# Last router tiles of an attention-plus-experts kernel: another order of the shared expert's first blocks, and another split of their products among the engines

## What was changed

The diff acts on the loop over the last tiles.

- TensorE: the gate matmuls of an early block stood between `stage_router` and `stage_xf`, and its up matmuls behind `stage_rank`. Now router, transposition, count and rank come first, and gate and up matmuls follow together.
- ScalarE: it made tanh, a copy of the gate, 0.5 tanh + 0.5 and a copy of up. Now it makes tanh and a copy of up scaled by 0.5; the order of `hot`, `softmax`, `stage_xf` and `norm2` changes too, and `softmax` stands between tanh and copy.
- VectorE: a new step makes (tanh + 1) * gate, reading the gate from PSUM.
- GpSimd: of two products in a block one is left.

```diff
 # GpSimd, early(n)
-                pool.wait_ge(g_out, n + 1)
-                pool.tensor_tensor(th, th, g, ALU.mult).then_inc(half_done, 1)
-                pool.wait_ge(half_done, n + 1)
+                pool.wait_ge(gs_ready, n + 1)
                 pool.wait_ge(u_out, n + 1)
-                pool.tensor_tensor(hs[0:rows_of, m, :], th, u, ALU.mult).then_inc(hs_early, 1)
+                pool.tensor_tensor(hs[0:rows_of, m, :], gs, us, ALU.mult).then_inc(hs_early, 1)
...
 # VectorE
+            def early(n):
+                rows_of = min(P, FS - n % FM * P)
+                th = SG[n % 2][0:rows_of, 0, :]
+                dve.wait_ge(th_ready, n + 1)
+                dve.scalar_tensor_tensor(th, th, 1.0, G[0:rows_of, :], ALU.add, ALU.mult).then_inc(gs_ready, 1)
...
             for u in range(LEFT, B):
-                run((rank_of_choice, u), (choose, u + 1), (ranks, u), (gates_of, u + 1), (largest, u + 2),
-                    (best_experts, u + 2), (rank_onehot, u))
+                run((rank_of_choice, u), (choose, u + 1))
+                if 1 <= u - LEFT <= EARLY:
+                    early(u - LEFT - 1)
+                run((ranks, u), (gates_of, u + 1), (largest, u + 2), (best_experts, u + 2), (rank_onehot, u))
...
 # ScalarE, early(n)
-                act.activation(th, G[0:rows_of, :], ACT.Tanh, scale=0.5).then_inc(th_ready, 1)
-                act.activation(g, G[0:rows_of, :], ACT.Copy).then_inc(g_emptied, 1)
-                act.wait_ge(th_ready, n + 1)
-                act.activation(th, th, ACT.Identity, scale=0.5, bias=half[0:rows_of, 0:1]).then_inc(g_out, 1)
+                act.activation(SG[n % 2][0:rows_of, 0, :], G[0:rows_of, :], ACT.Tanh, scale=0.5).then_inc(th_ready, 1)
+            def early_up(n):
                 act.wait_ge(u_done, n + 1)
-                act.activation(u, U[0:rows_of, :], ACT.Copy).then_inc(u_out, 1)
+                act.activation(SG[n % 2][0:rows_of, 1, :], U[0:rows_of, :], ACT.Copy, scale=0.5).then_inc(u_out, 1)
...
             softmax(LEFT + 1)
+            norm2((LEFT + 3) // GB, (LEFT + 3) % GB)
             for u in range(LEFT, B):
-                hot(u)
-                if u == LEFT:
-                    norm2((u + 3) // GB, (u + 3) % GB)
-                if u + 2 < B:
-                    softmax(u + 2)
                 if u + 3 < B:
                     stage_xf(u + 3, u + 3)
                 if u + 4 < B:
                     norm2((u + 4) // GB, u % GB)
+                hot(u)
                 if u - LEFT < EARLY:
                     early(u - LEFT)
+                if u + 2 < B:
+                    softmax(u + 2)
+                if u - LEFT < EARLY:
+                    early_up(u - LEFT)
...
 # TensorE, gate_or_up
                 elif k == 0 and n > 0:
-                    pe.wait_ge(g_emptied if unit == "g" else u_out, n)
+                    pe.wait_ge(gs_ready if unit == "g" else u_out, n)
...
             for u in range(LEFT, B):
                 n = u - LEFT
-                run((stage_router, u + 2),)
-                if n < EARLY:
-                    if n == 0:
-                        pe.wait_ge(x2_done, GB * (GROUPS - 1))
-                    for k in range(2):
-                        gate_or_up("g", n, k)
-                run((stage_xf, u + 3))
+                run((stage_router, u + 2), (stage_xf, u + 3))
                 if u < B - 1:
                     run((stage_count, u), (stage_rank, u + 1))
                 else:
                     pe.wait_ge(rank_used, B)
                     run((stage_table, u - 1), (stage_table, u))
                 if n < EARLY:
-                    for k in range(2):
-                        gate_or_up("u", n, k)
+                    if n == 0:
+                        pe.wait_ge(x2_done, GB * (GROUPS - 1))
+                    for unit in ("g", "u"):
+                        for k in range(2):
+                            gate_or_up(unit, n, k)
```

More of the change, by code:

```diff
@@ L81, in build @@
         spare = sb("spare", [P, 1])
-        half = sb("half", [P, 1])
         blank = sb("blank", [P, ROW])
@@ L138, in build @@
         ye = prod[:, :, :, :].rearrange("p r a c -> p r (a c)")[:, :, 0:L]
-        qT_rest = qT[:, :, :, :].rearrange("p g a c -> p (g a c)")[:, XR * ROW:XR * ROW + 3 * FN].rearrange(
+        qT_rest = qT[:, :, :, :].rearrange("p g a c -> p (g a c)")[:, XR * ROW:XR * ROW + 2 * FN].rearrange(
             "p (r c) -> p r c", c=FN)
-        prod_rows = prod[:, 0:3, :, :].rearrange("p r a c -> p r (a c)")
+        prod_rows = prod[:, 0:2, :, :].rearrange("p r a c -> p r (a c)")
         SG = (qT_rest, prod_rows)
@@ L191, in build @@
         ln1_scale, ln2_scale = sem("ln1_scale"), sem("ln2_scale")
-        g_done, u_done, th_ready, g_emptied, g_out, u_out, half_done, hs_early, silu_ready, hs_ready, z_done, z_added = [sem(n) for n in (
-            "shared_gate_done", "shared_up_done", "shared_tanh_ready", "shared_gate_emptied", "shared_gate_out", "shared_up_out", "shared_half", "shared_act_early",
+        g_done, u_done, th_ready, gs_ready, u_out, hs_early, silu_ready, hs_ready, z_done, z_added = [sem(n) for n in (
+            "shared_gate_done", "shared_up_done", "shared_tanh_ready", "shared_gate_ready", "shared_up_out", "shared_act_early",
             "shared_silu_ready", "shared_act_ready", "shared_down_done", "shared_added")]
@@ L338, in _ @@
             pool.memset(halfneg[:, :], -0.5).then_inc(s_const, 1)
-            pool.memset(half[:, :], 0.5).then_inc(s_const, 1)
             pool.memset(anti[:, :], 0.0).then_inc(s_const, 1)
@@ L344, in _ @@
             pool.memset(rows[:, :, :], 0.0).then_inc(s_const, 1)
-            pool.wait_ge(s_const, 7)
+            pool.wait_ge(s_const, 6)
             pool.affine_select(out=anti[:, :], in_=anti[:, :], compare_op=ALU.not_equal, fill=1.0,
@@ L405, in early @@
                 rows_of = min(P, FS - m * P)
-                th, g, u = SG[n % 2][0:rows_of, 0, :], SG[n % 2][0:rows_of, 1, :], SG[n % 2][0:rows_of, 2, :]
+                gs, us = SG[n % 2][0:rows_of, 0, :], SG[n % 2][0:rows_of, 1, :]
                 hs, _ = hs_of(n)
-                pool.wait_ge(g_out, n + 1)
-                pool.tensor_tensor(th, th, g, ALU.mult).then_inc(half_done, 1)
-                pool.wait_ge(half_done, n + 1)
+                pool.wait_ge(gs_ready, n + 1)
                 pool.wait_ge(u_out, n + 1)
-                pool.tensor_tensor(hs[0:rows_of, m, :], th, u, ALU.mult).then_inc(hs_early, 1)
+                pool.tensor_tensor(hs[0:rows_of, m, :], gs, us, ALU.mult).then_inc(hs_early, 1)
             def scale2(g):
@@ L850, in early @@
                 else:
-                    act.wait_ge(s_const, 7)
                     act.wait_ge(red_done, sums(H * GROUPS, False))
                     act.wait_ge(pool_red_done, sums(H * GROUPS, True))
-                act.activation(th, G[0:rows_of, :], ACT.Tanh, scale=0.5).then_inc(th_ready, 1)
-                act.activation(g, G[0:rows_of, :], ACT.Copy).then_inc(g_emptied, 1)
-                act.wait_ge(th_ready, n + 1)
-                act.activation(th, th, ACT.Identity, scale=0.5, bias=half[0:rows_of, 0:1]).then_inc(g_out, 1)
+                act.activation(SG[n % 2][0:rows_of, 0, :], G[0:rows_of, :], ACT.Tanh, scale=0.5).then_inc(th_ready, 1)
+            def early_up(n):
+                rows_of = min(P, FS - n % FM * P)
                 act.wait_ge(u_done, n + 1)
-                act.activation(u, U[0:rows_of, :], ACT.Copy).then_inc(u_out, 1)
+                act.activation(SG[n % 2][0:rows_of, 1, :], U[0:rows_of, :], ACT.Copy, scale=0.5).then_inc(u_out, 1)
             def silu_shared(n):
```

## What the kernel has to compute

```python
x = x + xattn(ctx, ctx, layernorm(x), taps, D, 8)      # 16 x 128 tokens of 256
xf = layernorm(x)                                      # 2048 tokens
scores = softmax(xf @ gate_w.T)                        # 64 experts
gate_vals, idx = top_k(scores, 6)
# pos: running count of each expert's choices, token after token; capacity 128
xe = xpad[buf]                                         # buf[expert, pos] = token
h = silu(xe @ w1.T) * (xe @ w3.T)                      # routed experts, inner 176
routed = sum over the 6 choices of gate * (h @ w2.T)
z = (silu(xf @ sw1.T) * (xf @ sw3.T)) @ sw2.T          # shared expert, inner 352
out = x + routed + z
```

## The kernel as it stood

| what | us |
|---|---|
| time, median of 3 runs | 441.77 |
| the three runs | 441.77, 441.79, 439.34 |
| the profiled execution, own time | 439.69 |
| its span in the profile | 438.0 |
| busy: TensorE, GpSimd, VectorE, ScalarE | 340.5, 303.6, 256.2, 124.0 |

### Profiler output for the unedited kernel

One profiled execution on the slowest core, in us unless ns is written; L12 is line 12 of the kernel. 1 busy time (PEld: TensorE's weight loads), 2 busy tenths in 40 slices (PEclk: granted clock), 3 DMA queues, 4 the chain that ended last, 5 costly groups with the idle time before them and its releaser, 6 DMA issues.

```text
span 438.0 us, 6628 instructions
## 1 busy us (share of the span) xinstructions
PE 340.5 (78%) x1786; PEld 261.1 (60%) x1786; DVE 256.2 (58%) x822; ACT 124.0 (28%) x361; POOL 303.6 (69%) x379
## 2 busy tenths in 40 slices
PE   0969595676757559949999999999999899999100
PEld 0858495576646436526877676786756577876000
DVE  5999989989989986742343333333333333343044
ACT  2143003112212239842323332232333222223000
POOL 9699699588397215576777788787777868887510
PEclk9999979969979979988999999999999999999655
DMA  8999930000000001014999999999999986555579
GB/s 278 391 384 366 352 127 13 13 15 15 27 13 14 13 15 38 28 32 122 224 219 258 249 259 263 256 225 265 249 236 236 227 223 130 87 80 73 76 227 341
DMA packets 42323, 72.93 MB, mean 167 GB/s; under 512 B 4912, under 2 KB 31024, under 8 KB 42160
## 3 DMA queue, kind: packets, MB, share of 16 engines
q1 hardware_dynamic: 30000, 55.21, 37.9%
q0 software_dynamic: 12288, 17.31, 22.4%
HBM read 55.19 MB, written 17.31 MB: 166 GB/s over the span
## 4 chain that ended last, share of the span: by engine, by line
PE 30%; DMA 16%; POOL 11%; issue 11%; DVE 4%; ACT 0%; SPq 0%; DVEq 0%; POOLq 0%
DMA routed_sum<-prod,slot_token 12%; PE bank L1172 8%; PE bank L1061 6%; POOL routed_sum L475 6%; PE bank L1079 3%; PE bank L1191 3%; PE bank L1193 3%; POOL qT L462 3%; DMA qT<-token_rows,slot_token 2%; PE bank L1157 2%; DMA kT<-routed_sum 2%; POOL kv L378 1%; DVE prod L528 1%; PE bank L983 1%; PE bank L1182 1%
## 5 line engine op out<-in xcount | busy, mean ns | idle before, releaser
L475 POOL DMA_INDIRECT routed_sum<-prod,slot_token x64 | 101.4, 1585 | 36.8 <-issue 11.3
L1172 PE MATMUL bank<-w_sb,xn 128*128 128x352 f32 x256 | 87.3, 464 | 0.3 <-ACT xn L924 0.3
L462 POOL DMA_INDIRECT qT<-token_rows,slot_token x64 | 67.9, 1060 | 20.2 <-issue 17.1
L378 POOL TENSOR_TENSOR kv<-kT 128x256 f32<-128x256 f32 (+1 forms) x128 | 63.8, 527 | 9.5 <-PE bank L985 9.4
L983 PE MATMUL bank<-kv,T 128*128 128x192 f32 x128 | 38.8, 389 | 36.5 <-DVE prod L528 22.4
L1172 PEld LDWEIGHTS bank<-w_sb,xn 128*128 128x128 f32 x256 | 49.1, 193 | 28.4 <-issue 12.7
L760 DVE TENSOR_SCALAR prod<-bank,gate 128x256 f32<-128x256 f32 x64 | 31.0, 484 | 59.3 <-PE bank L1193 32.2
L749 DVE TENSOR_TENSOR he<-ge,bank 128x176 f32<-128x176 f32 x64 | 21.6, 337 | 67.7 <-ACT ge L932 67.7
L932 ACT ACTIVATE ge<-bank 128x176 f32<-128x176 f32 x64 | 20.3, 317 | 132.2 <-PE bank L1172 132.2
L528 DVE TENSOR_TENSOR prod<-bank,qT 128x128 f32<-128x128 f32 (+1 forms) x192 | 51.5, 326 | 1.8 <-PE bank L985 1.6
L983 PEld LDWEIGHTS bank<-kv,T 128*128 128x128 f32 x128 | 22.8, 214 | 44.0 <-POOL kv L378 26.2
(11 more groups left out here) (110 smaller groups left out, 559.7 us busy)
## 6 DMA issues: line engine op xcount, KB each, us to landing
w_sb<-in_wa SPq DMA_DIRECT2D x64, 480.0 KB, 4.8
routed_sum<-blank SPq DMA_DIRECT2D x2, 2176.0 KB, 20.0
wb_sb<-in_wb SPq DMA_DIRECT2D x64, 48.0 KB, 4.8
token_rows<-rows SPq DMA_DIRECT2D x16, 136.0 KB, 1.8
T<-in_taps SPq DMA_DIRECT2D x4, 512.0 KB, 7.2
T<-routed_sum SPq DMA_DIRECT2D x4, 512.0 KB, 5.3
kT<-routed_sum SPq DMA_DIRECT2D x4, 512.0 KB, 5.6
out<-kT SPq DMA_DIRECT2D x4, 512.0 KB, 4.2
```

The source lines that it names most:

```text
L378: last = pool.tensor_tensor(kv[:, h % KVR, :, part].rearrange("p a (i j) -> p a i j", i=HH2), ki.unsqueeze(3).to_broadcast([P, LB * GB, HH ...
L462: pool.indirect_dma_start(out=xe[:, s, :], out_offset=None, in_=xf_dram, in_offset=bass.IndirectOffsetOnAxis(ap=slot_token[:, e:e + 1], ax ...
L475: pool.indirect_dma_start(out=acc_dram[i], out_offset=bass.IndirectOffsetOnAxis(ap=slot_token[:, e:e + 1], axis=0), in_=ye[:, j % YE_R, :] ...
L1172: last = pe.matmul(HH[j % 2][:, 0:2 * FI], lhsT=xeT[:, j % 2, k, :], rhs=w_sb[:, r, k * 2 * FI:(k + 1) * 2 * FI], start=k == 0, stop=k == 1)
```

## Measured

New time over old: 1.0094, so slower.

The changed kernel takes 444.5 us (median of 20 runs) where the kernel before takes 439.98 us (median of 20): a ratio of 1.0094 with a 95% interval of 1.0066 to 1.0122, or some 4.1 us more (2.9 to 5.4 by the interval). The ratio leaves out one slow execution on each side and is not the quotient of the two medians, which would be 1.0103. The profiled execution has 447.18 us and a span of 445.4, against 438.0 before.

A forecast was written before the change was run, and what follows sets the result against it. The prediction took TensorE to bound the loop over the last router tiles. It added 1.8 us for the displaced gate matmuls to 441.8 us, giving 443.6 us, range 440.3 to 446.3; the possible clock loss was not added.

The forecast's parts named there:

- TensorE is the limit in the loop, and a lighter ScalarE and GpSimd give nothing: Loop over the last router tiles: TensorE busy 5.00 us from 175 to 180 us; lightening other engines gains nothing there.
- The first block's gate matmuls will fall behind the wait, and some 1.8 us are added: Loop start: four gate matmuls leave the idle stretch before tile 12's transposition and follow the rank, adding some 1.8 us.
- A longer pause may also cost clock, some 2 us, possible but not likely: Loop start: a longer TensorE idle stretch might lower its clock again, adding some 2 us; held possible but not likely.
- The tail behind the last up matmuls stays: Loop end: last up matmuls release the copy, then one-hot scaling releases the last table matmuls; the 1.2 us tail stays.
- The way to a shorter time by an earlier rank of tile 15: Strongest faster case: the first block's move costs nothing and tile 15's earlier rank removes the 1.2 us tail, giving 440.6 us.

## Afterwards

### Why the prediction held in its main step, and where it fell short

The main cause of the measured loss is TensorE's order at the start of the loop. The change moves the first block's four gate matmuls from an idle stretch, in which TensorE waits for the rows of tile 12, to a place behind that wait. With these matmuls alone put back, and all else of the change kept, the kernel took 440.85 us against 440.76 before, a ratio of 1.000 (0.9965 to 1.0035).

- "TensorE is the limit in the loop, and a lighter ScalarE and GpSimd give nothing": it held. From 175 to 180 us TensorE was busy for all of 5.00 us before and after. With the first gate matmuls back in place the new split of the products left no difference in the time, and 0.41 us in the trace, of which 0.33 is a wait of the router for `softmax`.
- "The first block's gate matmuls will fall behind the wait, and some 1.8 us are added": it held in kind, and was somewhat large in size. With a spare copy of these matmuls in the idle stretch, which keeps TensorE at work but leaves the real ones where the change puts them, the way from the transposition of tile 12 to the first gather took 30.79 us against 29.20 before, 1.59 us more. Against 29.61 with the real ones put back and the new split kept, it is 1.18 us; the other 0.41 is the split's, as above.
- "A longer pause may also cost clock, some 2 us, possible but not likely": this step failed. It was left out of the sum, and the low clock appeared in both profiles of the changed kernel, and in the profile of a kernel with TensorE's new order and the old split. TensorE was idle for 2.1 to 2.5 us ahead of the transposition instead of 0.77; the granted clock behind it was 0.50, the lower of its two levels, and the first block of eight matmuls took 5.91 and 5.01 us in the two profiles of the changed kernel, where eight take 3.68 at the upper level. That alone is 2.23 and 1.33 us. The short matmuls from the transposition to the block took another 0.56 us: 1.46 instead of 0.90. Against the kernel with the spare copy, the changed one lost 33.55 - 30.79 = 2.76 us to it in one profile and 32.67 - 30.79 = 1.88 in the other. With the 1.59 us above, the whole is 3.5 to 4.35 us, which accounts for the 4.1 us measured; the forecast, 1.8 us, was less than half of that. The interval of the 20 executions starts at 2.9 us, which is also more than the some 1.8 us that the moved matmuls take. The profile before had the warning: between 154 and 158 us, behind an earlier idle stretch, the clock was 0.50 while matmuls ran.
- "The tail behind the last up matmuls stays": it held. Copy and last table matmuls are 1.15 us apart, against 1.19. The way to a shorter time by an earlier rank of tile 15 did not come about, because the one-hot scaling of tile 15 still stands behind that copy on ScalarE.
- The predicted time of 443.6 us lies near the measured 444.5 in part because it started from 441.8 us, the median of three runs before, where 20 runs gave 440.0. As a difference, the forecast was too small by some 2.3 us.

What stays open is how much of the whole time the clock alone takes in the mean of many executions. With the spare matmuls the ratio was 1.0057 (1.0018 to 1.0097) against 1.0094 and 1.0080 in two sets of runs of the changed kernel. With TensorE's new order and the old split, spare matmuls gave 1.0048 (1.0016 to 1.0080) against 1.0067 (1.0028 to 1.0105) without. Both point the same way, but the intervals overlap; the clock's part rests on the traces.

The clock of TensorE went two ways to a loss: in one profile of the changed kernel it was 0.98 from 162 to 164 us and fell to 0.50 in the idle stretch. In the other it had been 0.50 since 152 us, ahead of the loop, and rose between 168.5 and 169. This fall lies in an idle stretch of some 6 us that the kernel before has too, so it is not due to the change; that the idle stretch delayed the return is likely, but not shown. Filling the stretch does not make sure of the clock either: in one profile with spare matmuls (new order, old split) it was 0.50 while they ran, and four of them took 3.31 us instead of 1.94. The Trainium skill, "TensorE: Matmul & The Clock Gate", Part 1, says that the throttled clock is the default state, which activity releases, and that the place of the change differs from run to run. The traces agree: 0.50 to 166 us in one profile and 0.98 at 162 to 164 in the other, of the same program.

### What to carry to other kernels

When matmuls are moved in program order, look at what they fill: work that stands ahead of a wait can be free there, and costs most of its time behind it (here 1.2 to 1.6 of some 1.8 us), however short the wait looks once it is filled. On TensorE count the clock too: after the change the low clock cost more (1.9 to 2.8 us) than the displaced matmuls (1.2 to 1.6 us), and with four useless matmuls in the idle stretch the loop was shorter in the trace. A lighter load on engines that are not the limit showed nothing in the time.

### What the runs showed of the hardware

A full busy column hides a low clock. From 166 to 170 us TensorE counts as busy for 4.00 us before and after, at a granted clock of 1.00 and of 0.50. The granted clock tells it, and so does the duration of a known group of matmuls: 5.91 us for the eight of the first block, against 3.68 at 1.00. The count of matmuls (32 and 14) is no measure by itself, because it also depends on how many short ones lie in the stretch: the changed kernel with the spare copy has the same order behind them, and counts 23 at 1.00.

A small VectorE instruction can grow long beside a product of GpSimd. With the first gate matmuls put back, this is the same instruction (128x6, f32) beside a product of GpSimd, and earlier without one:

```profile
164.06 0.23 DVE L586 TENSOR_SCALAR rows<-ex,rsum 128x6 f32<-128x6 f32 x1
...
168.30 1.31 POOL L408 TENSOR_TENSOR T<-qT 128x512 f32<-128x512 f32 x1 [4.37 <-ACT qT L863]
168.33 1.31 DVE L586 TENSOR_SCALAR rows<-ex,rsum 128x6 f32<-128x6 f32 x1
```

0.23 us became 1.31, and it ended at 169.64, just behind the product's end at 169.61. The Trainium skill, "SBUF — State Buffer", section "SBUF: two separate sides", describes a port pair that VectorE and GpSimd share: one of them holds it for a whole instruction while the other is blocked, where VectorE's operation is of a kind that needs it. These lines agree with that, in one instruction; no run tests it. It cost nothing visible here: TensorE was busy for all of 5.00 us from 170 to 175.
